# A decoder layer on eight cores: the opening in halves over six PSUM banks, and the expert layer with earlier weights, a later second layer and sums shared by three engines

## The diff under test

In the opening, the first batch is normalised and turned in two halves, the turned tokens use six banks (those of the scores and of the turned probabilities), q and k are projected in quarters as each low part of the tokens is there, and the low parts of q and k come before the second batch is normalised. The values' weights are waited for in quarters. The order of the first loads changes, and there are more warm-up matmuls.

In the experts, sixteen first-layer quads and eight second-layer pairs of weights are loaded during the dispatch, and the second layer runs three sets behind. In the combination the columns go in three groups. ScalarE copies the product out of PSUM and GpSimd adds it; VectorE adds five of the last eight tiles.

```diff
-    WARM_UP = 32
+    BIAS_FIRST = 3
+    WARM_UP, WARM_AGAIN = 36, 10
...
+        ps_x = ps_s + ps_t
...
             for t in range(T):
                 sp.dma_start(x[:, 0, t], x_tiles[0][:, t]).then_inc(x_loaded[0][t], 16)
-            sp.dma_start(ident[:], ident_in).then_inc(ident_loaded, 16)
...
             load_weights(0)
+            sp.dma_start(ident[:], ident_in).then_inc(ident_loaded, 16)
...
-            def turn_tokens(b):
-                pe.wait_ge(normed, T * (b + 1))
+            def turn_tokens(b, ts):
+                pe.wait_ge(normed, T * b + ts[-1] + 1)
                 for k in range(C):
-                    bank = misc(use_of["x", b, k])
-                    for t in range(T):
-                        tr = nc.tensor.transpose(bank[:, t * P:(t + 1) * P], xn[:, b, t, k * P:(k + 1) * P], ident[:])
-                    tr.then_inc(m_full, 1)
+                    i = b * C + k
+                    if i >= len(ps_x) and ts[0] == 0:
+                        pe.wait_ge(x_low, i - len(ps_x) + 1)
+                    for t in ts:
+                        tr = nc.tensor.transpose(ps_x[i % len(ps_x)][:, t * P:(t + 1) * P],
+                                                 xn[:, b, t, k * P:(k + 1) * P], ident[:])
+                    if ts[-1] == T - 1:
+                        tr.then_inc(x_turned, 1)
...
                 if n >= 3:
                     pe.wait_ge(biased, n - 2)
+                else:
+                    pe.wait_ge(x_low, B * C)
...
-            turn_tokens(0)
-            project("q", 0, range(C))
-            project("k", 0, range(C))
-            for b in range(1, B):
-                turn_tokens(b)
+            turn_tokens(0, range(T // 2))
+            keep_warm(WARM_AGAIN)
+            turn_tokens(0, range(T // 2, T))
+            for k in range(C):
+                project("q", 0, range(k, k + 1))
+                project("k", 0, range(k, k + 1))
             for t in range(V_FIRST):
                 values(0, t, range(C))
+            for b in range(1, B):
+                turn_tokens(b, range(T))
...
-            statistics(0, 0)
-            normalise(0, 0, xn)
+            early, later = range(T // 2), range(T // 2, T)
+            statistics(0, 0, early)
+            spread(0, 0, early)
+            statistics(0, 0, later[:1])
+            normalise(0, 0, xn, early)
+            statistics(0, 0, later[1:])
+            spread(0, 0, later)
+            normalise(0, 0, xn, later)
             low_tokens(0)
             for b in range(1, B):
                 statistics(b, b)
-                normalise(b, b, xn)
+                spread(b, b)
             low_part("q", 0)
             low_part("k", 0)
             for b in range(1, B):
-                low_tokens(b)
+                normalise(b, b, xn)
             for t in range(V_FIRST):
                 take_values(0, t)
+            for b in range(1, B):
+                low_tokens(b)
...
-    SPLIT_RING, F2_RING = 4, 13
+    SPLIT_RING, LAST_AT = 4, HOME + 8
+    LAST = F2_PAIRS - LAST_AT + 6
+    LATER = {"home": range(6, 10), "home_more": range(10, 12), "more": range(12, 16)}
+    OUTER_LAG = 3
...
-    COMBINED = ((0, 256, 4), (256, 512, 8))
+    COMBINED = ((0, 256, 4), (256, 384, 6), (384, 512, 8))
+    FROM_DVE = (0, 2, 3, 5, 7)
...
+            for i in range(FIRST_AT):
+                sp.dma_start(f1_at(i), w["f1"][i]).then_inc(f1_loaded[2 * i // FIRST_AT], 16)
 
             for b in range(B):
 
                 sp.wait_ge(low_ready, T * (b + 1))
                 if b > 0:
                     sp.wait_ge(m_full, logits_at(b))
-                for i in range(LATE + b * T, LATE + (b + 1) * T):
-                    sp.dma_start(f1_at(i), w["f1"][i]).then_inc(late_loaded[b], 16)
+                for pair in range(HOME + b * T, HOME + (b + 1) * T):
+                    sp.dma_start(f2_at(0, pair), w["f2"][0, pair]).then_inc(f2_late_loaded[b], 16)
...
+            for i, v in enumerate(outs_by_scalar()):
+                n, first, end = out_of(v)
+                pool.wait_ge(copied, i + 1)
+                sums = x_rows[:, n, first:end]
+                nc.gpsimd.tensor_tensor(sums, sums, sums_out[:, i % TILES, 0:end - first], ALU.add).then_inc(summed, 1)
...
             for m in range(SETS):
                 for q in range(Q):
                     inner_layer(m * Q + q)
-                if m > 0:
-                    outer_layer(0, m - 1)
-            outer_layer(0, SETS - 1)
+                if m >= OUTER_LAG:
+                    outer_layer(0, m - OUTER_LAG)
+            for m in range(SETS - OUTER_LAG, SETS):
+                outer_layer(0, m)
...
-                    if part == 1:
-                        for v in range(i * TILES // PIECES, (i + 1) * TILES // PIECES):
-                            add_sums(v)
-            for v in range(TILES, OUTS):
-                add_sums(v)
+            for n in FROM_DVE:
+                v = 2 * TILES + n
+                _, first, end = out_of(v)
+                dve.wait_ge(c_full, v + 1)
+                if v >= Q:
+                    dve.wait_ge(c_free[v % Q], v // Q)
+                sums = x_rows[:, n, first:end]
+                nc.vector.tensor_tensor(sums, sums, upper[:, v % Q, 0:end - first], ALU.add).then_inc(c_free[v % Q], 1)
```

More of the change, by code:

```diff
@@ L103, in self_attention @@
     use_of, whole = {}, {}
-    turned = [[("x", b, k) for k in range(C)] for b in range(B)]
-    for use in turned[0] + [("q", 0), ("k", 0)] + sum(turned[1:], []) + [("v", 0, t) for t in range(V_FIRST)]:
+    for use in [("q", 0), ("k", 0)] + [("v", 0, t) for t in range(V_FIRST)]:
         use_of[use] = len(use_of)
@@ L222, in _ @@
             load_bias(0)
+            sp.dma_start(bv[:], w["bv"].partition_broadcast(P)).then_inc(bv_loaded, 16)
+            for h in range(1, BIAS_FIRST):
+                load_bias(h)
             stack_up(0)
-            for h in range(1, BIASES):
+            for h in range(BIAS_FIRST, BIASES):
                 load_bias(h)
@@ L251, in _, with deviation @@
             pool.wait_ge(zeroed, 1)
[L253 to L258, removed]
+            def deviation(i, b, first=0, end=T):
+                at = slice(first, end)
+                pool.wait_ge(s_mv, T * i + end)
+                nc.gpsimd.tensor_scalar(veps[:, at], mv[:, b, at, 1], EPS, None, ALU.add).then_inc(s_veps, 1)
+                pool.wait_ge(s_veps, i + 2 if end == T else 1)
+                nc.gpsimd.tensor_tensor(rstd[:, b, at], veps[:, at], minus_half[:, at], ALU.pow).then_inc(s_rstd, 1)
             def low_weights(c):
@@ L313, in project @@
                     pe.wait_ge(w_low, 2 * c + which + 1)
[L314 to L315 removed]
                 for k in ks:
+                    if cc < B:
+                        pe.wait_ge(x_low, b * C + k + 1)
                     for term, (w_part, x_part) in enumerate(TERMS):
@@ L326, in values @@
                     misc(i)
-                    pe.wait_ge(wv_low, C)
+                    pe.wait_ge(x_low, (b + 1) * C)
                 for k in ks:
+                    if b == 0 and t == 0:
+                        pe.wait_ge(wv_low, k + 1)
                     for term, (w_part, x_part) in enumerate(TERMS):
@@ L473, in _, with statistics @@
         def _(dve):
-            def statistics(i, b):
-                for t in range(T):
+            def statistics(i, b, ts=range(T)):
+                for t in ts:
                     if i == b and t < len(x_loaded[b]):
@@ L478, in statistics, with spread, normalise @@
                     nc.vector.bn_stats(stats[:, b, t, :], x[:, b, t, :]).then_inc(s_stats, 1)
-                dve.wait_ge(s_stats, T * (i + 1))
-                for t in range(T):
+            def spread(i, b, ts=range(T)):
+                dve.wait_ge(s_stats, T * i + ts[-1] + 1)
+                for t in ts:
                     nc.vector.bn_aggr(mv[:, b, t, :], stats[:, b, t, :]).then_inc(s_mv, 1)
-            def normalise(i, b, to):
-                dve.wait_ge(s_rstd, i + 1)
-                for t in range(T):
+            def normalise(i, b, to, ts=range(T)):
+                dve.wait_ge(s_rstd, i + 2 if ts[-1] == T - 1 else 1)
+                for t in ts:
                     nc.vector.tensor_scalar(to[:, b, t, :], x[:, b, t, :], mv[:, b, t, 0:1], rstd[:, b, t:t + 1],
@@ L1183, in expert_ffn @@
         y = [experts.y[:, at:at + AREA].rearrange("p (n r) -> p n r", r=QUADS) for at in (AREA, 0)]
-        f1_late = experts.y[:, 0:T * C * P * 2].rearrange("p (b s c n) -> p b s c n", b=B, s=T, c=C)
-        f1_last = experts.f1_last
+        f1_here = experts.y[:, AREA:2 * AREA].rearrange("p (s c n) -> p s c n", c=C, n=P)
+        f2_late = experts.y[:, 0:B * T * D].rearrange("p (s n) -> p s n", n=D)
+        sums_out = inner[:].rearrange("p q n -> p (q n)")[:, 0:L * C].rearrange("p (v n) -> p v n", n=WIDTH)
         def f1_at(i):
[L1188 to L1195, removed]
+            if i < FIRST_AT:
+                return f1_here[:, i]
+            if i < MORE_AT:
```

(103 more changed lines are left out.)

72 lines of the change are left out of this document (35 added, 37 removed).

## The program it belongs to

```python
x = x + L0_attn(layernorm(x))       # 16 heads of 32, L = 512, D = 512, bias rel_emb[h, i - j]
x = x + L0_xattn(ctx, layernorm(x)) # 120 context tokens, exp features of 64, out @ fc_w.T
# experts: g = groups of 32 tokens, e x s = 128 experts, f = 32
logits = einsum('bgtd,des->bgtes', grouped, controller) + tie
perm = (logits == max(logits, over t))
dispatched = einsum('bgtd,bgtes->bgesd', grouped, perm)
inner = relu(einsum('bgesd,desf->bgesf', dispatched, f1) + bias)
intermediate = einsum('bgesf,esfd->bgesd', inner, f2)
out = einsum('bgesd,bgtes->bgtd', intermediate, perm)
```

## Where the time went without the edit

| what | before |
|---|---|
| median of 3 runs | 502.21 us |
| profiled execution, its own time | 502.85 us |
| its span (slowest core) | 501.1 us |
| spans of the cores | 491.6 to 501.1 us |
| granted clock of the cores | 0.938 to 0.954 |
| PE, DVE, ACT, POOL busy | 87%, 60%, 58%, 18% |
| HBM read, written | 33.17 MB, 2.10 MB |

### Its profile

How to read it: one execution, slowest core, us unless ns; L and a number is a source line. 1 busy time by engine, 2 the same in 40 slices (tenths; PEclk the granted TensorE clock), 3 DMA queues, 4 the chain that set the end, 5 groups by cost and what they waited for, 6 DMA issues and landing times. The chain is left out here.

```text
span 501.1 us, 9296 instructions; the slowest of 8 cores (491.6 to 501.1 us)
## 1 busy us (share of the span) xinstructions
PE 435.7 (87%) x3288; PEld 314.1 (63%) x3288; DVE 302.4 (60%) x644; ACT 288.1 (58%) x790; POOL 89.4 (18%) x89
## 2 busy tenths in 40 slices
PE   4759999989998999999885799999999588988864
PEld 3538888666665657595432367777776455877621
DVE  3674558777867687778556635666733747011496
ACT  2422639779777786888556746666651345333540
POOL 1330100012102011010223522443530531000000
PEclk9768899999999999999998789999999979979988
DMA  8528840767186537420016090400000022892204
GB/s 219 138 64 188 221 99 0 170 189 168 39 184 180 125 70 210 106 64 3 0 20 194 9 287 1 169 2 2 2 0 1 21 85 84 219 352 77 72 27 143
DMA packets 33117, 52.66 MB, mean 105 GB/s; under 512 B 5311, under 2 KB 12607, under 8 KB 33071
## 3 DMA queue, kind: packets, MB, share of 16 engines
q1 hardware_dynamic: 33071, 52.06, 39.1%
HBM read 33.17 MB, written 2.10 MB: 70 GB/s over the span
## 5 line engine op out<-in xcount | busy, mean ns | idle before, releaser
L620 ACT ACTIVATE sa_prob<-sa_prob,sa_top 128x512 f32<-128x512 f32 x128 | 92.1, 721 | 50.0 <-DVE sa_top L532 48.9
L532 DVE CUSTOM_DVE_ANT_0 sa_prob<-sa_ps_s,sa_bias 128x512 f32<-128x512 f32 x128 | 85.5, 686 | 22.9 <-PE sa_ps_s L344 12.3
L354 PEld LDWEIGHTS sa_ps_t<-shared_ident,sa_prob 128*128 128x128 f32 x512 | 59.9, 140 | 37.3 <-ACT sa_prob L620 26.8
L354 PE MATMUL sa_ps_t<-shared_ident,sa_prob 128*128 128x128 f32 x512 | 78.1, 276 | 2.7 <-ACT shared_y L470 2.5
L344 PE MATMUL sa_ps_s<-sa_stack 128*128 128x512 f32 x128 | 60.7, 476 | 1.3 <-DVE sa_top L532 1.3
L935 PE MATMUL ca_ps_f<-ca_fc_split,ca_oT 128*128 128x512 f32 x192 | 53.8, 418 | 1.2 <-DVE tokens L1029 1.2
L470 DVE COPY shared_y<-sa_ps_t 128x512 f32<-128x512 f32 x62 | 42.7, 689 | 18.5 <-PE sa_ps_t L354 18.3
L1084 ACT ACTIVATE ca_prob<-ca_ps_s,ca_ntop 128x120 f32<-128x120 f32 x128 | 44.5, 365 | 3.5 <-DVE ca_ntop L1008 3.0
L318 PE MATMUL sa_ps_m<-early_xT_high,sa_w_parts 128*128 128x512 f32 x128 | 40.8, 400 | 5.1 <-DVE sa_split L505 3.6
L841 POOL TENSOR_TENSOR ca_prob<-ca_prob,ca_rtotal 128x480 f32<-128x480 f32 x32 | 34.4, 1079 | 58.3 <-DVE ca_rtotal L1014 58.3
L935 PEld LDWEIGHTS ca_ps_f<-ca_fc_split,ca_oT 128*128 128x128 f32 x192 | 34.6, 192 | 11.8 <-issue 2.7
(11 more groups left out here) (148 smaller groups left out, 769.1 us busy)
## 6 DMA issues: line engine op xcount, KB each, us to landing
sa_stack<-sa_split SPq DMA_DIRECT2D x128, 128.0 KB, 2.4
sa_bias<-in_skewed SPq DMA_DIRECT2D x16, 448.0 KB, 7.8
late_f<-in_f SPq DMA_DIRECT2D x28, 256.0 KB, 5.7
shared_y<-in_f SPq DMA_DIRECT2D x24, 256.0 KB, 5.1
late_f_last<-in_f SPq DMA_DIRECT2D x12, 256.0 KB, 4.5
ca_fc<-in_fc SPq DMA_DIRECT2D x1, 2048.0 KB, 11.9
out<-tokens SPq DMA_DIRECT2D x16, 128.0 KB, 1.9
tokens<-in_x SPq DMA_DIRECT2D x4, 256.0 KB, 4.2
```

The costliest lines, as they stand in the source:

```text
L354: tr = nc.tensor.transpose(ps_t[m % 3][:, t * P:(t + 1) * P], prob[:, h % PROBS, t, j * P:(j + 1) * P], ident[:])
L532: nc.vector.tensor_tensor_reduce(prob[:, hh % PROBS, t, :], ps_s[n % 3][:], bias[:, h % BIASES, off:off + L], -1.0, -LOWEST, ALU.add, ALU.min,
L620: nc.scalar.activation(tile, tile, ACT.Exp, bias=top[:, n % (2 * T):n % (2 * T) + 1], scale=-1.0, accum_out=total[:, cc, t, a:a + 1]).then ...
```

## Forecast, written ahead of the run

Bounds: the opening's chain to the first scores, TensorE in the expert layers, VectorE in the combination. 502.2 - 7 - 4.5 - 4 = 486.7 us, taken as 487.5 for some shift given back; range 482 to 494.

## Measured

Run time went down by 2.8%.

The changed kernel takes 487.78 us (median of 4 runs, 487.32 to 488.52) against 502.08 us before (4 runs): a ratio of 0.9715, interval 0.9681 to 0.9749. The profiled execution took 487.32 us, its span is 485.5 us (cores 476.9 to 485.5), the granted clock of the cores 0.961 to 0.976. The experiments ran on two other chips (B and C), where some executions had cores at a granted clock near 0.91: the spans and times given for them are those of cores above 0.93, and of executions in which all eight cores were.

What follows compares the result with a forecast made beforehand.

Steps and rivals of the forecast that it cites:

- 7 us from the opening: Opening: first projections near 15 us, low parts of q and k near 24.5, first scores at 34 to 35; 7 us gained.
- 4.5 from the two expert layers: Experts: second layer three sets behind hides three waits (4.4 us), exposes about 1.4; steadier clock gives 1.5; 4.5 us counted.
- 4 from the combination: Combining: VectorE keeps eight transposes (18 us) and five half-width additions, with a shorter tail; 4 us counted.
- 0.8 given back: Whole kernel: the terms sum to 486.7 us; 487.5 was taken, as some shift is usually given back.
- The term for a steadier clock: Experts: sets after a wait took 5.49 us instead of 3.84 at a lower granted clock; a steadier clock gives 1.5 us.
- The step that failed: Combining: after VectorE's last transpose, a tail of 3.5 us replaces 5.8 (from 492.9 us).
- The bound of 6 us: Combining: with 2.8 us of additions between transposes also going, up to 6 us could come; 4 was counted.
- The danger named for the other side: GpSimd's additions slow VectorE's transposes, extra DMA slows dispatch: 12 us or more back; 503 us with opening stalled.
- the later identity: Opening: stalling on the identity, now later, was part of the adverse case that gives 503 us.

## Review

### Why the prediction was right, and where it was not

The kernel became 14.3 us faster (502.08 to 487.78 us); 487.5 was forecast, with 7 us from the opening, 4.5 from the two expert layers and 4 from the combination, and 0.8 given back. The three places were right. Two sizes were off and cancelled, and one reason was wrong, so it owes much to luck that the number came within 0.3 us.

**The main cause is the opening, 9.7 us on the slowest core.** The first scores moved from 42.7 to 33.0 us, and the 385 us from there to the first expert layer kept their length to within 0.75 us. In the mean of the eight cores the opening gave 8.2 us, the layers 3.5 and the combination 2.1. With the new opening alone in the kernel before, the cores of another chip were 7.3 us faster (485.1 against 492.4 us in the mean). With the old order put back the first scores came 2.4 us later, and with the first batch turned whole 2.1 us later, on that chip. The rest was not taken apart: six banks and projections in quarters were not tried by themselves.

**The term of 7 us was too small by 2.7 us.** It counted from 42.0 us, where the first scores were at 42.7. It had the first projection at 15 us and the low parts of q and k done at 24.5; they came at 14.5 and 22.6, the latter 1.9 us early. From there to the first scores 9.5 to 10.5 us were forecast and 10.4 measured.

**What makes the opening shorter is the order of the work, and a part of that is clock.** TensorE's longest pause before the first scores is 3.2 us, where it was 7.7 and, ahead of the second turn of tokens, 5.1; its granted clock was 1.00 up to the first scores, where it had been 0.83 and then 0.78. VectorE's normalise of the second batch also became shorter, 4.21 us for four instructions that took 5.97, as a part of it now lies behind GpSimd's work.

**The layers: right sum, wrong reason.** It was said that the second layer three sets behind (a set is four groups of first-layer matmuls) hides TensorE's three waits of 1.47 us for ScalarE's evictions out of PSUM. The stage became 4.8 us shorter on the slowest core (45.7 to 41.0), near the 4.5 of the forecast, but not for that. With the second layer three sets behind, the weights early, and only ScalarE's evictions moved back behind the four activations of a set, the stage took 41.6 us instead of 38.6, the length it has with the old expert part on another chip (41.7 to 41.9): two waits of 1.47 us returned and the one of 1.4 at the end stayed, so the later second layer alone gained nothing. Evicting between activations hides them: ScalarE waits 0.53 us between two activations anyway, and one piece of an eviction takes 0.58. What the lag does is in the program: part 0 is evicted over the SBUF area that holds the first sixteen first-layer weights, so no eviction may come before these are used. The early weights gave no time that can be seen: with them kept and only the waits put back, the stage was as long as in the old expert part. It was also said that a set takes 5.49 us instead of 3.84 after such a wait; that held behind the first one (granted clock 0.68), and behind the second the set took 3.84. The term for a steadier clock, 1.5 us, fits the slowest core only: its stage ran at 0.90 before and 0.93 after, while on the other chips, where the old stage took 41.7 and the new one 38.6, the whole gain is the waits (3.1 us).

**The combination gave 1.9 us, not 4.** From the first transpose to the last addition it did become 4.0 us shorter (25.4 to 21.4), and the tail behind the last transpose shrank from 5.8 us (492.9 to 498.7) to 2.9 (478.1 to 480.9), with 3.5 forecast. The step that failed took the stores to follow as before. After the last addition the end came 2.4 us later before, and 4.6 us later in the changed kernel: stores of columns 256 to 511 are 128 KB each, eight of them start only when the last 128 columns are summed, and they are 1.05 MB. With four of them issued from ScalarE's queue 0.6 us was gained at most, with the DMA engines full (338 GB/s). VectorE also waited 0.80 us for ScalarE's evictions before its second four transposes, after a pause of 1.25 us in TensorE's issue that no wait explains. The bound of 6 us given beside the 4 does not follow from its terms: a tail shorter by 2.3 us and 2.8 us of additions between transposes make 5.1, and only three of the four pairs of additions lay between transposes (1.9 us).

**The danger named for the other side did not come.** GpSimd's additions did not slow VectorE's transposes (8.89 us for four with and without them). The extra loads in the dispatch cost 0.75 us at most on the slowest core, and over the eight cores of another chip the stretch from the scores to the layers is 380.9 us with the old expert part and 381.2 with the new. TensorE awaited the later identity until 10.25 us, and turned the second half of the batch only at 12.55, when VectorE had normalised it.

### What to carry to other kernels

In a chain of short stages, order the engine that several others wait for (here VectorE) so that TensorE never pauses long: an idle stretch can be paid once as the wait and again as half-speed matmuls behind it, as the pauses of 4.8 to 6.1 us here were, and warm-up matmuls ahead of the pause do not buy that back. Put evictions into the gaps between small activations rather than behind a set; here it was that order, not a longer lag, that freed the bank in time. When additions are spread over engines, look at what the stores then have to move at once. Storing the columns that are ready early by themselves would be the next thing to try; it was not run.

### What the runs showed of the hardware

VectorE's TENSOR_SCALAR on 128x512 f32 from SBUF to SBUF takes 0.53 us alone and 1.5 to 1.75 us beside GpSimd's TENSOR_TENSOR, which goes from 1.27 to 1.47 us. These are the eight of VectorE and the four of GpSimd on the values' weights in the changed kernel's opening:

```profile
L505 DVE TENSOR_SCALAR shared_y<-tokens,sa_mv,sa_rstd x8: 530/545/1752, 7.5 to 26.4; 128x512 f32<-128x512 f32 x8
L280 POOL TENSOR_TENSOR early_wv_low<-shared_y,early_wv_high x4: 1267/1284/1472, 20.3 to 24.0; 128x512 fp32r<-128x512 f32 x4
```

The numbers are the shortest, median and longest in ns. VectorE finishes about one instruction for each of GpSimd's. STREAM_TRANSPOSE from SBUF to SBUF (2.27 us for 128x2048) does not change beside GpSimd's additions. The Trainium skill, page "SBUF — State Buffer", section "Who interferes with whom", says that `tensor_scalar` can run in a mode that needs the port pair shared with GpSimd, that whoever comes first holds it for the whole instruction, and that an instruction of VectorE with one SBUF input outside such modes is not touched. The traces agree in both halves, with 1.5 us against 0.53 and with 8.89 us either way; in which mode the instruction ran they do not show.

The stage of the two layers took the slowest core of one chip 41.0 us and the cores of two other chips 38.6 us with the same expert part. On core 0 of one of those, a set of four groups of first-layer matmuls took 3.84 us throughout, at a granted clock of 1.00; here one took 4.56 us at 0.81.
